# Half-height passes in pairs for channels 128 to 191 of a mixer's products

## The chip, the cores and the metric

The kernel runs on one core of a Trainium2 chip. The metric is the device time of one execution in microseconds; the median of three runs of the kernel before is 541.29 us (540.13 to 543.96).

## The reference

The input is 8 images of 3 x 224 x 224 and 8 texts of 128 tokens with 192 channels. Each image is cut into 27 x 27 overlapping patches of 16 x 16 (step 8) and embedded to 192 channels; with a class token and the text there are 730 + 128 = 858 tokens an image. Then two layers are added to the stream, each on its layer norm:

```python
h = tok(x); h = concatenate([h, txt], axis=1)
h = h + attn(layernorm(h))   # the mixer
h = h + ffn(layernorm(h))    # 64 experts, soft dispatch and combine
```

The mixer, of which only this output is used:

```python
a = x @ W1 + b1                       # 192 -> 384
g = silu(x @ W2 + b2)                 # 192 -> 384
a = silu(causal_conv4(a) + conv_b)    # four taps along the tokens, each channel by itself
output = a * g @ Wf + bf              # 384 -> 192
```

The expert layer normalises tokens and `phi`, forms logits of tokens against 64 slots, takes a softmax over tokens (dispatch) and over slots (combine), runs each slot through its expert's two products (192 -> 768 -> 192) with a gelu between, and combines. All inputs and outputs are fp32.

The products x @ W1 and x @ W2 are what the change touches. They have a contraction of 192 channels, which is 128 and 64 more.

## The kernel before

One program drives the engines, each with its own instruction list and semaphores between them. Four lists matter here: TensorE (`pe`), ScalarE (`act`), VectorE (`dve`), GpSimd (`pool`). SyncE (`sp`) issues most transfers.

**Stages.** The mixer stage runs over the 8 images, one after the other, from about 29 to 330 us. On TensorE an image's turn is: six calls of `mixer_in` (channel tiles c = 0, 1, 2 of 128 of the 384; for each the convolution's product, gate = 0, and then the gate's, gate = 1), with transposes of the image before (`turn2`, L563) between some; the turned logits of the image before (`logits_turned`, L584, two column tiles of 64); the next image's patch embedding (`embed`, L493), with small products of the image before between its parts (L592, L597, L602, L609, L613); the mixer's output product (`mixer_out`, L544) and the next image's transposes (`turn1`, L506 and L507). The order is written out by hand in the loop over b. After the last image comes the expert stage (`first`, L770, and `second`, L796) over the weights of 64 experts, 71 MB of 1152 KB transfers into 14 slots of SBUF. Slots 0 to 3 are filled early; the others as buffers of the mixer stage fall free over them; from unit 14 on a slot is loaded again when TensorE has used it (`w_spent`). The last product (L825) combines.

**The precision of `mixer_in`.** TensorE runs the mixer's input products as fp32r. To keep accuracy, x and the weights are split in a high and a low part. XH2 and XL2 hold the normed tokens, transposed, channels on partitions; index 0 of their second dimension is channels 0 to 127, index 1 is channels 128 to 191, which lie twice: on partitions 0 to 63 and again on 64 to 127 (made by `twice` on GpSimd). W0H and W0L are the weights of channels 0 to 127, high and low. WRS holds channels 128 to 191: the high part on partitions 0 to 63 and the low part on 64 to 127. So one full-height pass of WRS against XH2[:, 1] gives high times high and low times high at once. Per piece of the tokens there are five passes: W0H, W0L, WRS against XH2, then W0H, WRS against XL2. The 858 tokens are two pieces, `PIECES`: 512 in one bank of PSUM and the rest in the next.

**Around it.** `mixer_in` waits for XH2 and XL2, for banks that are free (`mo_used`, `conv_done`), and, as gate of channel tile c > 0, for `g_silu`: ScalarE's silu of the gate of tile c - 1 (`gate_silu`, L888 and L889), since all gates share banks 4 and 5. ScalarE reads a convolution's product in `tap3` (L882), scaled by the last tap, into CV; VectorE adds the other three taps from PSUM (`conv`, L1111) and a correction (L1114); ScalarE takes the silu (L893); GpSimd multiplies with the gate (`gate`), for the last tile of the last image VectorE does (`last_gate`, L1152 and L1154); L544 follows. ScalarE's order is fixed: tap3 of tile 0, table load, gate silu 0, tap3 of tile 1, two X2T copies (L905), conv silu 0, two more copies, gate silu 1, tap3 of tile 2 and so on. VectorE, before an image's convolutions, adds the output product of the image before (`keep_out`, L1122), counts its norm (L1127, L1134, L1138) and writes XN2 (L1146).

`wide(i)` is the view of a product over both banks that ScalarE and VectorE read. Weights are prepared once: ScalarE copies the high parts (W0H, WRS), VectorE subtracts (L1221 for W0L, L1224 for the lower half of WRS). `Wt`, the patch filter, has its own place in SBUF; slots of the expert weights overlay the buffers of the mixer stage, and `free_from` asserts where each slot ends.

Of the kernel before, what the change touches and what calls it, by code (L numbers as in the profile page):

```python
# [20 lines left out]
F32 = mybir.dt.float32  # L21
F32R = mybir.dt.float32r
ALU = mybir.AluOpType
# [5 lines left out]
P = 128  # L29
D = 192  # L30
HALF = D // 2
HID = 384
# [6 lines left out]
SEQ = NIMG + NTXT  # L39
# [3 lines left out]
CH = 3  # L43
# [4 lines left out]
CUT = 512  # L48
# [6 lines left out]
UNIT = 3 * FF  # L55
# [3 lines left out]
SLOT_FREE = 4  # L59
MIXER_AT = 44032  # L60
SLOT_AFTER_EMBED = 8
SLOT_AFTER_MIXER = 11
# [3 lines left out]
EPS_LN = 1e-5  # L66
EPS_L2 = 1e-12
NEVER = -1e30
PIECES = ((0, CUT), (CUT, SEQ))


def now(x):
    return x() if callable(x) else x


def build(nc, xp, txt, wt, tb, cls, pos, w1, w2, chan, wf, bf, phi, scale, ew1, eb1, ew2, eb2, out):
    with ExitStack() as ctx:
# [3 lines left out]
        def sem(name):  # L81
            return ctx.enter_context(nc.semaphore(name))
# [10 lines left out]
        base = (now(nc.sbuf_base) + 31) // 32 * 32  # L93
        end = now(nc.sbuf_usable_end)
        at = [base]

        def here(name, shape, dt=F32, offset=None):
            size = 4
            for n in shape[1:]:
                size *= n  # L100
            start = at[0] if offset is None else offset
            t = nc.alloc_sbuf_tensor_at(name, shape, dt, offset=start)
            if offset is None:
                at[0] += (size + 31) // 32 * 32
            assert start + size <= end, (name, start + size, end)
            return t

        def free_from(slot):
            assert at[0] >= base + slot * UNIT * 4, (slot, at[0] - base)
# [4 lines left out]

        X = here("X", [P, WIDE])
        XD = here("XD", [P, CH, RUN, SPAN])
        Wt = here("Wt", [P, CH, 2, D])
        PB = here("PB", [P, RUN, D])
        XN = here("XN", [P, TILES, 2 * P])
        free_from(SLOT_AFTER_EMBED)  # L120
# [5 lines left out]
        W0L = here("W0L", [P, 2 * HID], F32R, offset=w0_at)  # L126
        W0H = here("W0H", [P, 2 * HID], F32R)
        WRS = here("WRS", [P, 2 * HID], F32R)
        free_from(SLOT_AFTER_MIXER)

        CV = here("CV", [P, CT, SEQ])
# [40 lines left out]
        WR = AG[:, 0, 0:2 * HID]  # L172
# [14 lines left out]
        FLAT = PS[:, :, :].rearrange("p b n -> p (b n)")  # L187

        def bank(i):
            return PS[:, i, :]  # L190

        def wide(i):

            return FLAT[:, i * 512:i * 512 + SEQ]

        def pair(i, rows=P, count=2):

# [25 lines left out]
        pos_ready, w0_high, w0_ready, wr_high, wr_ready = (sem(n) for n in ("pos_ready", "w0_high", "w0_ready", "wr_high", "wr_ready"))  # L223
# [25 lines left out]
        def wait(eng, s, n):  # L249

            if n > 0:
                eng.wait_ge(s, n)
# [69 lines left out]
        with nc.Block() as block:  # L322
# [156 lines left out]
            def _(pe):  # L479
# [30 lines left out]
                def mixer_in(b, c, gate):  # L510

                    first = G_BANK if gate else U_BANK[c]
                    cols = slice(gate * HID + c * P, gate * HID + (c + 1) * P)
                    if c == 0 and not gate:
                        pe.wait_ge(xh2_ready, b * 4 + 4)
                        wait(pe, mo_used, (b - 1) * 4 + 2)
                    if c == 1 and not gate:
                        wait(pe, mo_used, b * 4)
                    if c == 0 and gate:
                        wait(pe, mo_used, (b - 1) * 4 + 3)  # L520
                    if c == 2 and not gate:
                        pe.wait_ge(conv_done, b * CT + 1)
                    if c > 0 and gate:
                        pe.wait_ge(g_silu, b * CT + c)
                    for part, x in ((0, XH2), (1, XL2)):
                        if part:
                            pe.wait_ge(xl2_ready, b * 4 + 4)
                        passes = ((W0H, 0), (W0L, 0), (WRS, 1)) if part == 0 else ((W0H, 0), (WRS, 1))
                        for n, (lo, hi) in enumerate(PIECES):
                            for k, (w, s) in enumerate(passes):  # L530
                                mm = nc.tensor.matmul(bank(first + n)[:, 0:hi - lo], w[:, cols], x[:, s, lo:hi],  # L531
                                                      start=(part == 0 and k == 0), stop=(part == 1 and k == 1))
                    mm.then_inc(g_done if gate else u_done, 1)

                def mixer_out(b, q):
# [99 lines left out]
                for c in range(CH):  # L635
# [3 lines left out]
                    for t in range(FIRST):  # L639
                        for r in range(2):  # L640
                            a, j = divmod(r * GRID + t, RUN)
                            mm = nc.tensor.matmul(bank(FIRST_BANK[t])[0:ROWS, 0:D], XD[:, c, j, a:a + ROWS], Wt[:, c, r, :],
                                                  start=(c + r == 0), stop=(c + r == CH))
# [8 lines left out]
                for s in range(2):  # L652
                    mm = nc.tensor.matmul(bank(S_BANK)[0:HALF, 0:EXP], ones[0:HALF, 0:HALF], PSQ[:, s, :], start=(s == 0), stop=(s == 1))
# [7 lines left out]
                for b in range(B - 1):  # L661
                    before, after = b > 0, True
                    s = b - 1
                    mixer_in(b, 0, 0)
                    mixer_in(b, 0, 1)
                    mixer_in(b, 1, 0)
                    if before:
                        turn2(s, 0)
# [49 lines left out]
                s = last - 1  # L718
# [98 lines left out]
                for j in range(B // 2):  # L817
                    for q in range(4):

                        _, t0, count = LAST[q]  # L820
                        wait(pe, o_ready, (j - 1) * 8 + 4 + q + 1 if j > 0 else 0)
                        for k in range(count):
                            for h in range(2):
                                rows = slice(h * EXP, h * EXP + EXP)
                                mm = nc.tensor.matmul(bank(h * 4 + q)[:, k * D:(k + 1) * D], CTt[rows, j, (t0 + k) * P:(t0 + k + 1) * P], YB[rows, j, :],  # L825
                                                      start=True, stop=True)
                                if k == count - 1:
                                    mm.then_inc(o_done[h], 1)

            @block.scalar  # L830
            def _(act):
# [46 lines left out]
                def tap3(b, c):  # L878

                    act.wait_ge(u_done, b * CT + c + 1)  # L880
                    wait(act, ag_ready, 2 * ((b - 1) * CT + c + 1))
                    nc.scalar.activation(CV[:, c, :], wide(U_BANK[c]), ACT.Identity, scale=CHAN[:, c, TAPS - 1:TAPS]).then_inc(last_tap, 1)  # L882

                def gate_silu(b, c):
                    act.wait_ge(g_done, b * CT + c + 1)
                    wait(act, mo_done, b * 4)
                    bias = CHAN[:, c, TAPS + 2:TAPS + 3]
                    nc.scalar.activation(AG[:, c, 0:RUN * ROWS].rearrange("k (t p) -> k t p", t=RUN), tiles_of(wide(G_BANK)), ACT.Silu, bias=bias)  # L888
                    nc.scalar.activation(AG[:, c, tile_cols(RUN)], wide(G_BANK)[:, NIMG:SEQ], ACT.Silu, bias=bias).then_inc(g_silu, 1)  # L889
# [50 lines left out]
                nc.scalar.activation(W0H[:, :], W0[:, :], ACT.Identity).then_inc(w0_high, 1)  # L940
                nc.scalar.activation(WRS[:, :], WR, ACT.Identity).then_inc(wr_high, 1)
                act.wait_ge(eps_ready, 1)
# [121 lines left out]
            def _(dve):  # L1064
# [156 lines left out]
                nc.vector.tensor_tensor(W0L[:, :], W0[:, :], W0H[:, :].bitcast(F32), ALU.subtract).then_inc(w0_ready, 1)  # L1221
                shift1(0, slice(0, FIRST), first_root, first_rstd)
                dve.wait_ge(wr_high, 1)
                nc.vector.tensor_tensor(WRS[P // 2:P, :], WR[P // 2:P, :], WRS[P // 2:P, :].bitcast(F32), ALU.subtract).then_inc(wr_ready, 1)  # L1224
                dve.wait_ge(in_const, N_CONST)
                nc.vector.tensor_tensor(PSQ[:, :, :], PHI[:, :, :], PHI[:, :, :], ALU.mult).then_inc(phi_sq, 1)
                dve.wait_ge(in_txt0, 16)
# [28 lines left out]
                for b in range(B - 1):  # L1256
                    before, after = b > 0, True
                    s = b - 1
# [94 lines left out]
                s = last - 1  # L1353
# [101 lines left out]
```

## Time and profile before

| | before |
|---|---|
| median of 3 runs | 541.29 us |
| the profiled execution, whole | 543.6 us |
| its span, first to last instruction | 541.8 us |
| mean granted TensorE clock | 0.939 |
| TensorE busy | 461.3 us (85%), 2980 matmuls |
| VectorE, ScalarE, GpSimd busy | 289.1, 215.5, 161.2 us |
| matmul records of L531 | 480 (48 calls of ten) |
| matmuls of L531, mean | 363 to 393 ns |

Busy times are shares of the span; matmuls overlap, and a record lasts longer than the distance to the next start, so the cost of a matmul in a sequence is read from the distance of starts. A granted clock of 1.00 is 2.4 GHz, 0.50 is 1.2 GHz. An fp32 product that isn't fp32r (L493, L544, L602, L825 and others) leaves two records.

### The profile page before, as it was taken

The page shows a single profiled execution, that of the slowest core. Times are in us where ns is not written, and L with a number is a line of the kernel's source. Part 1 is how long each engine was busy: PE and PEld are TensorE (multiplying, and loading weights), DVE is VectorE, ACT ScalarE, POOL GpSimd, SP SyncE. Part 2 cuts the span into 40 slices and gives each one's busy share as a digit, 9 for nine tenths or more (in the row PEclk, how much of TensorE's full clock was granted, in tenths as well). Part 3 has the DMA queues.
Part 4 walks back from the last instruction along what each step waited for, and adds up shares of the span by engine and source line. Part 5 has one row for each costly group of instructions (what it writes and reads, how often), then busy time and mean ns, then how long its engine had stood idle before and what let it go on. Part 6 is the DMA issues. An engine that isn't in the chain of part 4 may idle for free.

```text
span 541.8 us, 7736 instructions
## 1 busy us (share of the span) xinstructions
PE 461.3 (85%) x2980; PEld 352.5 (65%) x2980; DVE 289.1 (53%) x760; ACT 215.5 (40%) x357; POOL 161.2 (30%) x183
## 2 busy tenths in 40 slices
PE   5679999999999999999999999998687664757861
PEld 5669878988988989979979988853121221212461
DVE  0776595795785795785796787552010110101263
ACT  2446564674684584684583683331000100000000
POOL 4365513513513522532531330033303023030300
PEclk9979999999999999999999997999778889888988
DMA  6890200200200200200000376449999999999447
GB/s 197 276 396 3 88 1 0 88 1 1 87 2 1 87 1 0 87 2 0 2 0 1 113 306 281 175 170 400 407 412 401 422 397 414 409 393 408 171 146 246
DMA packets 23055, 94.69 MB, mean 175 GB/s; under 512 B 4143, under 2 KB 7984, under 8 KB 18026
## 3 DMA queue, kind: packets, MB, share of 16 engines
q1 hardware_dynamic: 19186, 90.43, 43.1%
q10 hardware_dynamic: 1784, 3.36, 2.0%
q0 software_dynamic: 2048, 0.41, 0.4%
q8 instruction: 23, 0.38, 0.3%
q14 instruction: 14, 0.11, 0.1%
HBM read 88.51 MB, written 5.27 MB: 173 GB/s over the span
## 4 chain that ended last, share of the span: by engine, by line
PE 53%; DMA 20%; DVE 13%; ACT 5%; issue 4%; SPq 3%; ACTq 0%; POOL 0%; DVEq 0%
DMA STAGE<-in_ew 17%; PE PS L493 16%; PE PS L531 9%; PE PS L544 9%; PE PS L770 3%; DVE CV L1111 3%; DMA XN<-in_cls 2%; PE PS L609 2%; PE PS L584 2%; PE PS L825 2%; PE PS L796 2%; DVE XN L1146 2%; SPq L276 1%; DVE H L1417 1%; DVE XS L1242 1%
## 5 line engine op out<-in xcount | busy, mean ns | idle before, releaser
L493 PE MATMUL PS<-Wt,XD 128*122 128x192 f32 x528 | 90.9, 328 | 0.0
L493 PEld LDWEIGHTS PS<-Wt,XD 128*122 128x122 f32 x528 | 85.0, 185 | 5.6 <-issue 4.9
L1111 DVE SCALAR_TENSOR_TENSOR CV<-PS,CHAN,CV 128x857 f32<-128x857 f32 (+2 forms) x72 | 79.8, 1108 | 5.6 <-ACT CV L882 3.7
L441 POOL TENSOR_TENSOR AG<-AG,CV 128x732 f32<-128x732 f32 x23 | 48.9, 2124 | 102.7 <-ACT CV L893 102.7
L770 PE MATMUL PS<-STAGE,XPD 128*32 128x384 f32 x384 | 54.9, 610 | 23.5 <-DMA STAGE<-in_ew 23.5
L1329 DVE COPY HS<-PS 128x384 f32<-128x384 f32 x8 | 4.5, 558 | 117.3 <-PE PS L770 117.3
L796 PE MATMUL PS<-STAGE,HG 128*32 128x384 f32 x384 | 52.4, 566 | 15.9 <-DMA STAGE<-in_ew 14.8
L299 POOL DMA_DIRECT2D YB<-YS x56 | 30.1, 545 | 114.0 <-ACT YS L1041 114.0
L544 PE MATMUL PS<-Wf,AG 128*122 128x192 f32 (+1 forms) x336 | 61.6, 336 | 1.3 <-DVE AG L1154 1.3
L544 PEld LDWEIGHTS PS<-Wf,AG 128*122 128x122 f32 (+1 forms) x336 | 56.0, 192 | 1.6 <-DVE AG L1154 1.5
L770 PEld LDWEIGHTS PS<-STAGE,XPD 128*32 128x32 f32 x384 | 16.3, 134 | 57.9 <-DMA STAGE<-in_ew 33.6
L796 PEld LDWEIGHTS PS<-STAGE,HG 128*32 128x32 f32 x384 | 16.0, 124 | 48.3 <-DMA STAGE<-in_ew 23.6
L531 PE MATMUL PS<-XH,W0H 128*128 128x512 f32 x96 | 37.8, 393 | 4.9 <-ACT AG L889 4.3
L451 POOL COPY XD<-X 128x762 f32<-128x762 f32 x14 | 21.9, 1595 | 50.3 <-PE PS L493 50.2
L531 PE MATMUL PS<-XH,W0L 128*128 128x512 f32 x96 | 35.2, 367 | 0.0
L531 PE MATMUL PS<-XH,WRS 128*128 128x512 f32 x96 | 35.2, 366 | 0.0
L531 PE MATMUL PS<-XL,W0H 128*128 128x512 f32 x96 | 34.9, 364 | 0.0
L531 PE MATMUL PS<-XL,WRS 128*128 128x512 f32 x96 | 34.7, 363 | 0.0
L1041 ACT ACTIVATE YS<-PS 128x384 f32<-128x384 f32 x7 | 3.4, 491 | 67.9 <-PE PS L796 67.9
L1036 ACT ACTIVATE HS<-PS 128x384 f32<-128x384 f32 x8 | 3.9, 491 | 65.6 <-PE PS L770 65.6
L1070 DVE TENSOR_TENSOR H<-PS,PB 122x384 f32<-122x384 f32 x24 | 13.1, 547 | 28.2 <-PE PS L493 28.2
L893 ACT ACTIVATE CV<-CV,CB 128x858 f32<-128x858 f32 x24 | 24.2, 1010 | 6.9 <-DVE CV L1114 6.3
(144 smaller groups left out, 799.2 us busy)
## 6 DMA issues: line engine op xcount, KB each, us to landing
STAGE<-in_ew SPq DMA_DIRECT2D x63, 1152.0 KB, 21.5
X<-in_xp SPq DMA_DIRECT2D x7, 1134.0 KB, 6.3
out<-H SPq DMA_DIRECT2D x4, 504.0 KB
out<-H ACTq DMA_DIRECT2D x4, 504.0 KB
STAGE<-in_ew SPq DMA_DIRECT2D x2, 576.0 KB, 18.2
YB<-YS POOLq DMA_DIRECT2D x56, 6.0 KB, 5.2
X<-in_xp SPq DMA_DIRECT2D x1, 753.5 KB, 7.4
H<-in_txt SPq DMA_DIRECT2D x1, 672.0 KB, 6.5
```

The costliest lines, as they stand in the source:

```text
L299: eng.dma_start(YB[n:n + EXP + 1:EXP, :, :], YS[TILE * p + B * k:TILE * p + B * k + B, g % 2, k * D:(k + 1) * D]).then_inc(sent, 16)
L441: nc.gpsimd.tensor_tensor(img, img, tiles_of(CV[:, c, :]), ALU.mult).then_inc(ag_ready, 1)
L451: nc.gpsimd.tensor_copy(XD[:, c, :, :], src).then_inc(xd_ready, 1)
L493: mm = nc.tensor.matmul(bank(E_BANK[q])[0:ROWS, k * D:(k + 1) * D], XD[:, c, j, a:a + ROWS], Wt[:, c, r, :], start=(c + r == 0), stop=(c + ...
L531: mm = nc.tensor.matmul(bank(first + n)[:, 0:hi - lo], w[:, cols], x[:, s, lo:hi], start=(part == 0 and k == 0), stop=(part == 1 and k == 1))
L544: mm = nc.tensor.matmul(bank(O_BANK[q])[0:rows, k * D:(k + 1) * D], AG[:, c, tile_cols(t)], Wf[:, c, :], start=(c == 0), stop=(c == CT - 1))
L584: mm = nc.tensor.matmul(bank(S_BANK)[h * EXP:(h + 1) * EXP, :], PHN[0:rows, k, :], X2T[0:rows, k, t0:t0 + 4, :].rearrange("k t p -> k (t p)"),
L770: mm = nc.tensor.matmul(bank(H_BANK + n)[TILE * p:TILE * p + TILE, 0:HID], XPD[:, g % 2, p, c, :], STAGE[:, (u + p) % SLOTS, at:at + HID], ...
L796: mm = nc.tensor.matmul(bank(Y_BANK + g % 2)[TILE * p:TILE * p + TILE, 0:2 * D], HG[:, j, 2 * B * p:2 * B * p + TILE], w, start=(j == 0), ...
L893: nc.scalar.activation(CV[:, c, :], CV[:, c, :], ACT.Silu, bias=CB2[:, c, :]).then_inc(c_silu, 1)
L1070: nc.vector.tensor_tensor(H[0:ROWS, b, 2 * q:2 * q + 2, :], src, PB[0:ROWS, 2 * q:2 * q + 2, :], ALU.add).then_inc(emb_used, 1)
L1111: nc.vector.scalar_tensor_tensor(out=cv[:, d:SEQ], in0=wide(U_BANK[c])[:, 0:SEQ - d], scalar=CHAN[:, c, k:k + 1], in1=cv[:, d:SEQ], op0=AL ...
```

## The change

The tokens are cut into near halves, 430 and the rest, instead of 512 and the rest. The first piece now lies at the end of its bank (from column 82, `SKIP`), so that `wide(i)` stays one contiguous range. WRS holds the high part of channels 128 to 191 on both halves of the partitions, and a new buffer WRL holds their low part on both. The passes over channels 128 to 191 use 64 partitions: piece 0 partitions 0 to 63, piece 1 partitions 64 to 127, with `tile_position` 0 and 64 of the rows, one right behind the other, into two banks. Three such pairs (WRS and WRL against XH2, WRS against XL2) stand where four full-height matmuls of WRS stood. A call has 12 matmuls instead of 10. On VectorE the one subtraction runs over 128 partitions instead of 64. Wt moves to the place of expert slot 4, which is loaded once the embedding is done, and makes room for WRL.

```diff
-PIECES = ((0, CUT), (CUT, SEQ))
+PIECES = ((0, 430), (430, SEQ))
+SKIP = CUT - PIECES[0][1]
+WT_AT = SLOT_FREE * UNIT * 4
...
-        Wt = here("Wt", [P, CH, 2, D])
+        Wt = here("Wt", [P, CH, 2, D], offset=base + WT_AT)
+        assert WT_AT + CH * 2 * D * 4 <= MIXER_AT
...
+        WRL = here("WRL", [P, 2 * HID], F32R)
+        at[0] = max(at[0], base + SLOT_AFTER_MIXER * UNIT * 4)
...
-            return FLAT[:, i * 512:i * 512 + SEQ]
+            return FLAT[:, i * 512 + SKIP:i * 512 + SKIP + SEQ]
...
-                        passes = ((W0H, 0), (W0L, 0), (WRS, 1)) if part == 0 else ((W0H, 0), (WRS, 1))
                         for n, (lo, hi) in enumerate(PIECES):
-                            for k, (w, s) in enumerate(passes):
-                                mm = nc.tensor.matmul(bank(first + n)[:, 0:hi - lo], w[:, cols], x[:, s, lo:hi],
-                                                      start=(part == 0 and k == 0), stop=(part == 1 and k == 1))
+                            at = SKIP * (1 - n)
+                            for k, w in enumerate((W0H, W0L) if part == 0 else (W0H,)):
+                                nc.tensor.matmul(bank(first + n)[:, at:at + hi - lo], w[:, cols], x[:, 0, lo:hi], start=(part == 0 and k == 0), stop=False)
+
+                        for w in (WRS, WRL) if part == 0 else (WRS,):
+                            for n, (lo, hi) in enumerate(PIECES):
+                                rows, at = slice(n * (P // 2), (n + 1) * (P // 2)), SKIP * (1 - n)
+                                mm = nc.tensor.matmul(bank(first + n)[:, at:at + hi - lo], w[rows, cols], x[rows, 1, lo:hi], start=False, stop=(part == 1),
+                                                      tile_position=(n * (P // 2), 0))
                     mm.then_inc(g_done if gate else u_done, 1)
...
-                nc.vector.tensor_tensor(WRS[P // 2:P, :], WR[P // 2:P, :], WRS[P // 2:P, :].bitcast(F32), ALU.subtract).then_inc(wr_ready, 1)
+                nc.vector.tensor_tensor(WRL[:, :], WR, WRS[:, :].bitcast(F32), ALU.subtract).then_inc(wr_ready, 1)
```

## Rows read from the trace of the kernel before

**Rows 1.** The page, part 4: the chain that ended last, by line.
```profile
DMA STAGE<-in_ew 17%; PE PS L493 16%; PE PS L531 9%; PE PS L544 9%; PE PS L770 3%; DVE CV L1111 3%; DMA XN<-in_cls 2%; PE PS L609 2%; PE PS L584 2%; PE PS L825 2%; PE PS L796 2%; DVE XN L1146 2%; SPq L276 1%; DVE H L1417 1%; DVE XS L1242 1%
```

**Rows 2.** Stretches: length, PE, PEld, DVE, ACT, POOL busy, clock, DMA share, GB/s.
```profile
149.00:188.00 39.00, 39.00 (x241) 34.87 (x240) 29.09 (x75) 25.75 (x42) 14.82 (x13) 1.00 0.09 31
354.00:520.00 166.00, 119.25 (x879) 46.05 (x880) 22.49 (x100) 13.59 (x27) 34.66 (x65) 0.87 0.91 360
```

**Rows 3.** TensorE's timeline, image 3, second call: start, length, instruction.
```profile
151.06 0.40 PE L531 MATMUL PS<-XH,W0H 128*128 128x512 f32 x1
151.30 0.40 PE L531 MATMUL PS<-XH,W0L 128*128 128x512 f32 x1
...
153.02 0.40 PE L531 MATMUL PS<-XH,W0H 128*128 128x512 f32 x1
```

**Rows 4.** TensorE's timeline, image 1, full-height and 64-row products in turn.
```profile
89.34 2.11 PE L493 MATMUL PS<-Wt,XD 128*122 128x192 f32 x12
91.29 0.27 PE L597 MATMUL PS<-ident,MX 128*64 128x128 f32 x1
91.40 2.11 PE L493 MATMUL PS<-Wt,XD 128*122 128x192 f32 x12
93.44 0.43 PE L602 MATMUL PS<-DM,ones 64*128 64x64 f32 x2
93.80 4.16 PE L493 MATMUL PS<-Wt,XD 128*122 128x192 f32 x24
97.90 1.51 PE L609 MATMUL PS<-XN,DT 128*64 128x192 f32 x14
```

**Rows 5.** The weight loads' timeline at L597 and at L602.
```profile
91.13 0.11 PEld L597 LDWEIGHTS PS<-ident,MX 128*64 128x64 f32 x1
...
93.44 0.29 PEld L602 LDWEIGHTS PS<-DM,ones 64*128 64x128 f32 x2 [0.23 <-issue]
```

**Rows 6.** One group of L825, 64-row operands of both halves: matmuls, loads.
```profile
525.39 2.55 PE L825 MATMUL PS<-YB,CTt 64*128 64x192 f32 x28 [1.04 <-DVE H L1417]
...
525.39 2.25 PEld L825 LDWEIGHTS PS<-YB,CTt 64*128 64x128 f32 x28 [1.34 <-DVE H L1417]
```

**Rows 7.** TensorE's timeline, fifth and sixth calls of images 2 and 3.
```profile
117.96 0.48 PE L531 MATMUL PS<-XH,W0H 128*128 128x512 f32 x1
...
120.58 0.50 PE L531 MATMUL PS<-XH,W0H 128*128 128x512 f32 x1 [0.42 <-ACT AG L889]
120.92 0.40 PE L531 MATMUL PS<-XH,W0L 128*128 128x512 f32 x1
...
158.40 0.48 PE L531 MATMUL PS<-XH,W0H 128*128 128x512 f32 x1
...
160.44 0.45 PE L531 MATMUL PS<-XH,W0H 128*128 128x512 f32 x1
```

**Rows 8.** TensorE's waits: total us, times, longest.
```profile
PE PS L531 <- ACT AG L889: 4.3, 6, 2.1
```

**Rows 9.** The chain of waits in order of time, image 2.
```profile
120.28 0.26 ACT AG L889
```

**Rows 10.** The chain of waits in order of time, image 7.
```profile
319.28 0.99 ACT CV L882
...
326.67 4.20 PE PS L544 x12
```

**Rows 11.** TensorE's timeline, image 0: first call, end of third, fourth.
```profile
29.43 0.77 PE L531 MATMUL PS<-XH,W0H 128*128 128x512 f32 x1 [0.61 <-ACT XH L876]
...
37.83 0.32 PE L531 MATMUL PS<-XL,WRS 128*128 128x346 f32 x1
40.28 0.50 PE L531 MATMUL PS<-XH,W0H 128*128 128x512 f32 x1 [2.12 <-ACT AG L889]
```

**Rows 12.** VectorE's two subtractions: count, duration in ns, start, form.
```profile
L1224 DVE TENSOR_TENSOR WRS<-AG,WRS x1: 955/955/955, 21.7 to 21.7; 64x768 fp32r<-64x768 f32 x1
...
L1221 DVE TENSOR_TENSOR W0L<-W,W0H x1: 925/925/925, 20.5 to 20.5; 128x768 fp32r<-128x768 f32 x1
```

## The prediction

> **What bounds the kernel now.** I read the chain of waits first. By line it gives 17% of the span to the expert weights' transfers and 16%, 9% and 9% to three TensorE lines of the mixer stage, L531 among them [rows 1]. The view by stretches separates the two regimes: from 149 to 188 us TensorE is busy for all of its 39.00 us at full clock and the DMA engines for 9% of the time, while from 354 to 520 us the DMA engines are busy 91% and TensorE has gaps [rows 2]. So up to about 350 us TensorE sets the pace, and the expert stage behind it is a stream of transfers whose slots come free by TensorE's work. That stream can't start earlier or catch up, so time won or lost in the mixer stage moves the end by the same amount. The change edits L531 in the mixer stage; hence its timeline, instruction by instruction.
>
> **One call of the mixer's product now.** `mixer_in` issues ten matmuls, five on 512 columns and five on 346. A wide one is followed after 0.24 us, and the whole call takes 153.02 - 151.06 = 1.96 us for 5 x 858 columns, 0.457 ns a column [rows 3]. There are 6 calls an image, 48 in all.
>
> **Term 1, fewer columns.** Two of five full-height passes go. A full pass of both pieces costs 0.457 x 858 = 0.392 us, so -0.784 us a call. Three half-height passes come, each a pair of 430 columns. If the two of a pair stream side by side, a pair takes 0.197 us and the three 0.59; net -0.19 us a call. Does the trace show such pairs? L825 has 64-row operands in the upper and lower half of the partitions by turns. Its 28 matmul records of 192 columns span 2.55 us, less 0.32 for the last one's own length: 13 steps of a pair in 2.23, less 0.10 for the first weights, 0.164 us a step [rows 6]. A single full-height record of 192 columns takes (91.29 - 89.34) / 12 = 0.163 us [rows 4]. So two half-height ones cost what one full-height one does, and I take 0.197. The lower bound is the same; the upper one, both in sequence, is 0.394, or +0.59 us a call. L825 multiplies plain fp32 at twice the time a column, so it shows the pairing but not at the fp32r rate. The Trainium skill ("TensorE: Matmul & The Clock Gate", section "Measured speedup vs the span model") gives four quarter-height tiles a measured 3.07 times instead of 4; if a pair lost in that proportion, an estimate of 0.26 us instead of 0.197, a call would cost 0.18 more and the forecast would be some 8 us higher. L825 shows no such loss, and the sum goes by L825.
>
> **Term 2, going from full height to half and back.** This is what decides. L597 and L602 are both short products between long runs of L493, both with a semaphore wait. L597 is full height. Twelve L493 from 89.34 end their streaming at 91.29, and it starts at 91.29: no loss; its weights were loaded from 91.13, while L493 still ran [rows 4, 5]. L602 has 64 rows. Twelve L493 from 91.40 end at 91.40 + 12 x 0.1625 = 93.35, but it starts at 93.44, 0.09 late, and its weight load starts at 93.44 too, after 0.23 us idle that the profile puts on "issue", not on a semaphore [rows 4, 5]. Back again: 24 L493 from 93.80 should end at 97.70; L609 (another tile shape) starts at 97.90. Of these 0.20 us, 0.09 are L609's own change of shape and 0.11 the first L493's weights loaded in the open [rows 4]. L531 after a stop shows the load in fp32r: 120.58 to 120.92 is 0.34 where 0.235 is 512 columns by the rate above, 0.105 [rows 7]. So a change of height costs 0.09 + 0.11 = 0.20 us in either direction. A new call has full, half, full, half, and then full of the next: four changes, 0.80 us. After the sixth call of images 1 to 6 the next work is L584, which changes tile shape already; one change less. Bounds of a change: 0.09 if the weights load ahead after all; 0.27 if the old matmul must leave the array altogether (its record, 0.32, less 0.16 streamed) and the load follows. L602 and L609 are the nearest rows, so 0.20.
>
> **Sum of a call:** -0.19 + 0.80, some **+0.60 us** on TensorE: some 2.56 instead of 1.96.
>
> **What covers it.** In image 2 the chain of waits runs through VectorE's and ScalarE's work on norm and convolution into the gate's silu (from 120.28), and that lets the sixth call start at 120.58, later than TensorE was ready [rows 9]. The fifth call there takes 120.58 - 117.96 = 2.62, against 160.44 - 158.40 = 2.04 in image 3 without a stop: 0.58 lost, where the idle shown is 0.42 [rows 7]. TensorE's waits on that silu are 4.3 us in 6, of which one is 2.1 (image 0) [rows 8]; the other five lose 2.2 and, as idle counts only from the recorded end, 0.16 after the streaming, 5 x 0.16 more: 3.0 us. A slower TensorE first eats these.
> - Images 1 to 6: 6 x (6 x 0.60 - 0.20) = 20.4, less 3.0: 17.4 us.
> - Image 0: TensorE ends call three at about 38.0 (a narrow matmul from 37.83) and stands until 40.28 [rows 11]. That hides the first three calls' 1.8 us, and a little over, since the first runs at the lower clock (0.77 us for the record that is 0.48 in image 3) [rows 11, 7]; 0.1 left. Three calls follow in the open: 1.9 us.
> - Image 7: ScalarE reads the fifth call's result from 319.28, as soon as it stands, and from there runs the convolution chain that lets L544 start at 326.67 [rows 10]. Five calls count, 3.0 us; the sixth lies beside that chain.
>
> Together 22.3, say **+22 us**. The full-width subtraction on VectorE at the start costs nothing: L1224 takes 955 ns for 64 partitions of 768 elements from 21.7 us on, L1221 925 ns for 128 partitions, and TensorE starts L531 at 29.43, held by ScalarE's copy XH; should it lengthen, 6 us hide it [rows 12, 11]. Another place of Wt moves no transfer (the slot over it is loaded after all embedding); the offset in PSUM leaves the reads as long as they were. With these at nothing, no further DMA or wait is added.
>
> The profiled execution has 541.8 us of span and 543.6 in all; the sum against it gives 565.6. The median of the runs is 2.3 lower, 541.3, so I forecast 541.3 + 22 = **563 us**.
>
> **Rivals.**
> - *The weights run ahead through a change of height.* A change costs 0.09, a call +0.17, and after the cover about 5 us in all remain: 546. For it: in L825 the loads of both halves go on beside matmuls, at 0.08 us a record [rows 6]. Against: a full-height pass occupies both halves, and L602's load did not start [rows 5]. The Trainium skill ("TensorE: Matmul & The Clock Gate", section "The mechanism" of its part on packing) has weight loads pulled ahead of running matmuls where the row groups don't conflict; by that alone loads inside a half-height group would be hidden, and whether one crosses a change of height no row shows but L602's. Chance 0.06.
> - *The change of height is free* (other side: not slower). L602's delay would then be its own wait on VectorE's diagonal. Each call wins 0.19, but in images 1, 2, 4, 6 only the sixth counts, as the silu chain is the bound (0.8 in all); images 3 and 5 yield up to 0.3 more each before they meet that chain (1.0), images 0 and 7 some 0.7: -2.5 us, **539**. It decides below 0.19 / 4 = 0.05 us a change. Against: L609 shows the same 0.09 in the same place, and L602's idle is put on no semaphore. Chance 0.06.
> - *The pairs don't run side by side in fp32r.* A call costs 0.60 + 0.59 = 1.19; the added 0.59 in 44 calls (without three of image 0 and the last) makes 26 us more: **589**. For it: L825's columns come at half the rate, so a second result a cycle into the accumulators isn't shown. Against: its pairs lose nothing at all. Chance 0.08.
> - The forecast's case has 0.80.
>
> **How the numbers follow.** With 0.27 a change, a call costs 0.88 and the sum is some 34 us: 575. With 0.15 it is 0.40 and some 13 us: 554. The forecast's own range is 554 to 574. Down to 553 and up to 575 it leaves out the three rivals, 0.20 together. Changes under 1% (5.4 us) can't be told from none by this measurement. Faster by over 1% needs under 535.9, below even the free case, 0.02. Within 1% (to 546.7) lie the free case and most of the first rival, 0.09. Slower takes 0.89.
>
> **What would show it.** In the timeline after: a call of about 2.56 us with 12 records; the second of each pair starting within 0.01 us of the first, and pair to pair 0.197; around each change 0.09 more and a first matmul 0.11 longer; weight loads at these places not ahead. The silu stops of images 1 to 6 gone, about 3.4 us longer from image to image where there was no stop, and the expert stage as before but later. I am wrong if loads run ahead of a change of height, if a pair takes 0.39, or if the granted clock falls during the mixer calls.

## The result and the profile after

The kernel after takes 562.2 us in the median, against 542.5 before; the ratio is 1.036 (95% interval 1.033 to 1.039), so it is slower, by 19.7 us. The forecast was +22 us and 563 us. One of the five executions, at 571.3 us, counts as slow and is left out of the ratio. The profiled execution took 566.05 us, against 543.6 us before. The same program timed a second time, beside three experiments, gave 567.4 us and 1.044 (1.040 to 1.048); what the traces show of that scatter is part of what follows.

The page of the kernel after, its span, its engines and its chain of waits:

```profile
span 564.3 us, 7928 instructions
...
PE 488.6 (87%) x3076; PEld 340.0 (60%) x3076; DVE 290.4 (51%) x760; ACT 215.8 (38%) x357; POOL 160.7 (28%) x183
...
PE 68%; DMA 19%; issue 4%; DVE 3%; SPq 3%; ACT 1%; ACTq 0%; POOL 0%; DVEq 0%
DMA STAGE<-in_ew 17%; PE PS L498 15%; PE PS L536 13%; PE PS L554 10%; PE PS L541 9%; PE PS L780 3%; PE PS L573 2%; DMA XN<-in_cls 2%; PE PS L619 2%; PE PS L594 2%; PE PS L806 2%; PE PS L835 2%; SPq L281 1%; PE PS L511 1%; DVE H L1427 1%
...
L536 PE MATMUL PS<-XH,W0H 128*128 128x430 f32 x96 | 41.0, 427 | 0.6 <-ACT XH L886 0.6
```

The chain by engine in the kernel before:

```profile
PE 53%; DMA 20%; DVE 13%; ACT 5%; issue 4%; SPq 3%; ACTq 0%; POOL 0%; DVEq 0%
```

`mixer_in` is now L536 (full height) and L541 (half height): 13% and 9% of the chain, where L531 had 9% [rows 1]. VectorE's 13% of the chain became 3%: the silu stops [rows 8, 9] are gone, and the one wait left on a call is the first image's 0.6 us on XH.

One call, the third of image 2, in TensorE's timeline of the kernel after (start, length, instruction), to be read against [rows 3]:

```profile
120.65 0.47 PE L536 MATMUL PS<-XH,W0H 128*128 128x430 f32 x1
120.95 0.36 PE L536 MATMUL PS<-XH,W0L 128*128 128x430 f32 x1
121.15 0.36 PE L536 MATMUL PS<-XH,W0H 128*128 128x428 f32 x1
121.35 0.35 PE L536 MATMUL PS<-XH,W0L 128*128 128x428 f32 x1
121.64 0.47 PE L541 MATMUL PS<-XH,WRS 64*128 64x430 f32 x2
121.94 0.35 PE L541 MATMUL PS<-XH,WRL 64*128 64x428 f32 x2
122.22 0.65 PE L536 MATMUL PS<-XL,W0H 128*128 128x430 f32 x2
122.81 0.46 PE L541 MATMUL PS<-XL,WRS 64*128 64x430 f32 x2
123.20 1.08 PE L573 MATMUL PS<-ident,XN 128*96 128x128 f32 x8
```

The call takes 123.20 - 120.65 = 2.55 us. Within one height the step is 0.20 us (120.95, 121.15, 121.35). Into the half height it is 0.29 (121.35 to 121.64), 0.09 more, and the first pass after a change takes 0.30 (121.64 to 121.94), 0.10 more. Two matmuls of a pair ("x2") last 0.35 us together, as long as one: they run side by side. The weight loads of the same stretch:

```profile
121.15 0.19 PEld L536 LDWEIGHTS PS<-XH,W0L 128*128 128x128 f32 x1
121.63 0.19 PEld L541 LDWEIGHTS PS<-XH,WRS 64*128 64x128 f32 x2 [0.29 <-issue]
121.74 0.19 PEld L541 LDWEIGHTS PS<-XH,WRL 64*128 64x128 f32 x2
122.22 0.30 PEld L536 LDWEIGHTS PS<-XL,W0H 128*128 128x128 f32 x2 [0.29 <-issue]
```

WRL's load starts while WRS's pair still runs; the loads at 121.63 and 122.22 start only with their own matmul, after idle put on "issue": the mark of L602 in [rows 5], now at each change of height.

### The profile page after: what moved, and what is told of

The parts are those of the page before. It is cut to its first block, busy times and chain, and to the rows that moved or that the text cites. A ratio compares the mean times of both kernels' runs of the same rounds, so it can differ in the third digit from the quotient of the medians.

```text
span 564.3 us, 7928 instructions
## 1 busy us (share of the span) xinstructions
PE 488.6 (87%) x3076; PEld 340.0 (60%) x3076; DVE 290.4 (51%) x760; ACT 215.8 (38%) x357; POOL 160.7 (28%) x183
## 4 chain that ended last, share of the span: by engine, by line
PE 68%; DMA 19%; issue 4%; DVE 3%; SPq 3%; ACT 1%; ACTq 0%; POOL 0%; DVEq 0%
DMA STAGE<-in_ew 17%; PE PS L498 15%; PE PS L536 13%; PE PS L554 10%; PE PS L541 9%; PE PS L780 3%; PE PS L573 2%; DMA XN<-in_cls 2%; PE PS L619 2%; PE PS L594 2%; PE PS L806 2%; PE PS L835 2%; SPq L281 1%; PE PS L511 1%; DVE H L1427 1%
## 5 line engine op out<-in xcount | busy, mean ns | idle before, releaser
L1121 DVE SCALAR_TENSOR_TENSOR CV<-PS,CHAN,CV 128x857 f32<-128x857 f32 (+2 forms) x72 | 79.8, 1108 | 25.9 <-ACT CV L892 24.2
L780 PE MATMUL PS<-STAGE,XPD 128*32 128x384 f32 x384 | 54.8, 606 | 23.4 <-DMA STAGE<-in_ew 23.4
L554 PE MATMUL PS<-Wf,AG 128*122 128x192 f32 (+1 forms) x336 | 61.7, 337 | 1.3 <-DVE AG L1164 1.3
L554 PEld LDWEIGHTS PS<-Wf,AG 128*122 128x122 f32 (+1 forms) x336 | 56.1, 192 | 1.6 <-DVE AG L1164 1.5
L780 PEld LDWEIGHTS PS<-STAGE,XPD 128*32 128x32 f32 x384 | 16.2, 132 | 57.9 <-DMA STAGE<-in_ew 33.8
L536 PE MATMUL PS<-XH,W0H 128*128 128x430 f32 x96 | 41.0, 427 | 0.6 <-ACT XH L886 0.6
L536 PE MATMUL PS<-XH,W0L 128*128 128x430 f32 x96 | 35.9, 374 | 0.0
L536 PE MATMUL PS<-XL,W0H 128*128 128x430 f32 x96 | 33.1, 428 | 0.0
L892 ACT ACTIVATE CV<-PS,CHAN 128x858 f32<-128x858 f32 x24 | 23.4, 975 | 24.1 <-PE PS L541 18.2
L875 ACT ACTIVATE XN<-H,SMALL 128x192 f32<-128x192 f32 x56 | 25.5, 534 | 2.8 <-DVE SMALL L1101 2.3
```

Source lines behind the costliest of these rows:

```text
L536: nc.tensor.matmul(bank(first + n)[:, at:at + hi - lo], w[:, cols], x[:, 0, lo:hi], start=(part == 0 and k == 0), stop=False)
L554: mm = nc.tensor.matmul(bank(O_BANK[q])[0:rows, k * D:(k + 1) * D], AG[:, c, tile_cols(t)], Wf[:, c, :], start=(c == 0), stop=(c == CT - 1))
L780: mm = nc.tensor.matmul(bank(H_BANK + n)[TILE * p:TILE * p + TILE, 0:HID], XPD[:, g % 2, p, c, :], STAGE[:, (u + p) % SLOTS, at:at + HID], ...
L875: nc.scalar.activation(XN[:, t, 0:D], H[:, b, t, :], ACT.Identity, bias=nm1[:, t:t + 1], scale=rs1[:, t:t + 1]).then_inc(norm1, 1)
L1121: nc.vector.scalar_tensor_tensor(out=cv[:, d:SEQ], in0=wide(U_BANK[c])[:, 0:SEQ - d], scalar=CHAN[:, c, k:k + 1], in1=cv[:, d:SEQ], op0=AL ...
```

## The experiments

**Two changes of height a call.** All full-height passes first, then the three pairs.

```diff
-                    for part, x in ((0, XH2), (1, XL2)):
...
+                    pe.wait_ge(xl2_ready, b * 4 + 4)
+                    for k, (w, x) in enumerate(((W0H, XH2), (W0L, XH2), (W0H, XL2))):
+                        for n, (lo, hi) in enumerate(PIECES):
...
+                    for k, (w, x) in enumerate(((WRS, XH2), (WRL, XH2), (WRS, XL2))):
+                        for n, (lo, hi) in enumerate(PIECES):
```

> The kernel after with each call's passes regrouped: six full-height matmuls (W0H and W0L against XH2, W0H against XL2), then the three half-height pairs. Two changes of height a call instead of four, the same streaming. Theory (a change costs 0.19 us, about 0.09 late start and 0.10 weights in the open): a call of 2.54 - 2 x 0.19 = 2.16 us; 3.14 us an image longer than before becomes some 1.0, of which the silu stops hide part; the whole some 8 to 10 us above before minus cover, near 547, and about 14 us below the kernel after. Rival (the changes are free and the half-height matmuls themselves are slow, 0.30 us a pair): a call stays at 2.54 and the time at 562. Rival (the cost is a matter of the number of matmuls, 12 instead of 10): also 562.

Measured: 551.6 us, 1.017 (1.013 to 1.020). The second call of image 3 in its timeline:

```profile
154.07 0.67 PE L534 MATMUL PS<-XH,W0H 128*128 128x430 f32 x2
154.57 0.55 PE L534 MATMUL PS<-XH,W0L 128*128 128x430 f32 x2
154.96 0.56 PE L534 MATMUL PS<-XL,W0H 128*128 128x430 f32 x2
155.46 0.46 PE L538 MATMUL PS<-XH,WRS 64*128 64x430 f32 x2
155.76 0.36 PE L538 MATMUL PS<-XH,WRL 64*128 64x430 f32 x2
155.95 0.36 PE L538 MATMUL PS<-XL,WRS 64*128 64x430 f32 x2
156.24 0.47 PE L534 MATMUL PS<-XH,W0H 128*128 128x430 f32 x1
```

156.24 - 154.07 = 2.17 us for the same twelve matmuls: 0.38 less than 2.55 for two changes fewer, 0.19 each, and pair to pair is 0.19 (155.76 to 155.95). Both rivals fall. The total is 4 us over the 547 expected. The view of waits shows where: the edit moved the wait for XL2 to the head of the call.

```profile
PE PS L534 <- DVE XL L1108: 4.2, 5, 1.4
```

**Full height in place of the pairs** (the result adds the high and low parts of channels 128 to 191 twice).

```diff
-                                mm = nc.tensor.matmul(..., w[rows, cols], x[rows, 1, lo:hi], start=False, stop=(part == 1),
-                                                      tile_position=(n * (P // 2), 0))
+                                mm = nc.tensor.matmul(..., w[:, cols], x[:, 1, lo:hi], start=False, stop=(part == 1))
```

> The kernel after with its three half-height pairs made six full-height matmuls on the same columns; it then adds high parts twice and low parts twice. No change of height inside or between calls, but 20% more columns than before: 12 matmuls of 430 or 428 columns. Theory: 12 x 0.197 = 2.36 us a call, 0.18 less than the kernel after although it streams 1.29 us worth of columns where the kernel after streams 0.59; together some 6 to 8 us below the kernel after, near 555. Rival (the cost lies in the extra matmuls and not in the height): no less than the kernel after, 562 or more.

Measured: 558.1 us, 1.028 (1.023 to 1.032), 4 us below the kernel after in its first timing. A call of image 3 runs from 157.88 to 160.25 in its timeline, 2.37 us:

```profile
157.88 0.36 PE L536 MATMUL PS<-XH,W0H 128*128 128x430 f32 x1
...
159.86 0.56 PE L541 MATMUL PS<-XL,WRS 128*128 128x430 f32 x2
160.25 0.38 PE L572 MATMUL PS<-ident,XN 128*96 128x128 f32 x2
```

Streaming a third more than the kernel after, without a change of height, is faster than the pairs. The number of matmuls isn't the cost. The total missed the 6 to 8 us expected against the first timing's median; between the two profiled executions it is 564.3 - 556.6 = 7.7 us of span.

**The cut into near halves alone**, on the kernel before.

```diff
-PIECES = ((0, CUT), (CUT, SEQ))
+PIECES = ((0, 430), (430, SEQ))
+SKIP = CUT - PIECES[0][1]
...
-                                mm = nc.tensor.matmul(bank(first + n)[:, 0:hi - lo], w[:, cols], x[:, s, lo:hi],
+                                mm = nc.tensor.matmul(bank(first + n)[:, SKIP * (1 - n):SKIP * (1 - n) + hi - lo], w[:, cols], x[:, s, lo:hi],
```

> The kernel before with the cut of the tokens alone: 430 and 428 instead of 512 and 346, the same ten full-height matmuls, the product placed from column 82 of its bank. Theory: 10 x 0.197 = 1.96 us a call as before, 541 to 543 in all. Rival (the shorter pieces or the shifted place cost VectorE's or ScalarE's reads, or the wide matmuls were cheaper a column): VectorE's convolution steps longer than 1108 ns on average and a time over 547.

Measured: 542.9 us, 1.0015 (0.9993 to 1.0036). The third call of image 3 takes 157.27 - 155.31 = 1.96 us. VectorE's convolution step has a median of 1109 ns, against 1108 before. The rival falls.

**Both matmuls of a pair on one half.**

```diff
-                                rows, at = slice(n * (P // 2), (n + 1) * (P // 2)), SKIP * (1 - n)
+                                rows, at = slice(0, P // 2), SKIP * (1 - n)
...
-                                                      tile_position=(n * (P // 2), 0))
+                                                      tile_position=(0, 0))
```

> The kernel after with both matmuls of each pair on partitions 0 to 63, tile position 0; same result, same number of matmuls and changes of height. Theory (the pair streams side by side only because its halves differ): a pair takes 0.39 instead of 0.20, a call 2.54 + 0.59 = 3.13 us, and the whole 44 x 0.59 = 26 us more than the kernel after, near 588. Rival (two half-height matmuls also overlap on one half, or the pair gains nothing today): 562.

Measured: 604.9 us, 1.114 (1.110 to 1.119). In its timeline at image 3:

```profile
184.05 0.47 PE L536 MATMUL PS<-XH,W0H 128*128 128x430 f32 x1
...
184.75 0.36 PE L536 MATMUL PS<-XH,W0L 128*128 128x428 f32 x1
185.03 0.66 PE L541 MATMUL PS<-XH,WRS 64*128 64x430 f32 x2
185.53 0.55 PE L541 MATMUL PS<-XH,WRL 64*128 64x430 f32 x2
...
187.18 0.42 PE L573 MATMUL PS<-ident,XN 128*96 128x128 f32 x2
```

The pair at 185.53 lasts 0.55 us where it lasted 0.35, and the call 187.18 - 184.05 = 3.13, as worked out: side by side is worth 0.58 us a call, and it comes from the two halves. The step into the half height is 0.28 us here too (184.75 to 185.03), so that price belongs to the height and not to the alternation of the two halves. The total is 17 us above the 588 expected. Between the profiled executions 12.2 us of the excess lie ahead of image 1 (85.56 against 73.32 us), where three calls in the open would give 1.8: in image 0 the clock stays at 1.2 GHz beyond 60 us (below).

**One change of height a call.** As in the first experiment, with the order of the groups reversed in two gate calls.

```diff
+                    groups = [(((W0H, XH2), (W0L, XH2), (W0H, XL2)), 0), (((WRS, XH2), (WRL, XH2), (WRS, XL2)), 1)]
+                    if gate and c != 1:
+                        groups.reverse()
```

> The kernel after with each call's passes in two groups (six full-height matmuls, three half-height pairs) and the order of the groups reversed in the gate calls of channel tiles 0 and 2, so that neighbouring calls meet in the same height. Changes of height an image: one inside each of six calls, and one into the transposes after calls 3 and 4, of which only 0.13 us shows. Theory: 6 x 0.19 + 2 x 0.13 = 1.40 us lost against 6 x 0.19 = 1.16 gained by the fewer columns, +0.25 us an image, hidden in the images with a silu stop: 542 to 545, same as before within 1%, while the half-height pairs are all still there. A call with one change takes 1.96 us. Rival (half-height work itself is slow or needs the order of the change): 547 or more.

Measured: 545.1 us, 1.004 (1.001 to 1.006), at the upper edge of what was expected. It has the stops on XL of the first experiment (4.3 us in 5).

**The same, with the wait for XL2 ahead of its own pass.**

```diff
-                    pe.wait_ge(xl2_ready, b * 4 + 4)
...
+                            if x is XL2:
+                                pe.wait_ge(xl2_ready, b * 4 + 4)
```

> As the kernel with one change of height a call, but the wait for XL2 stands ahead of the pass that reads XL2 (third of its group) and no longer at the start of the call, where TensorE lost 4.3 us in 5 waits on VectorE's XL. Theory: those stops go, about 0.7 us in each of four images; 545.1 - 2.9 = 542 us, within 0.5% of before: one change of height a call costs as much as the fewer columns bring. Rival (something else in the regrouped order costs the 0.4%): 545 again.

Measured: 544.8 us, 1.004 (1.002 to 1.007). The stops on XL are gone, but not the 2.9 us: in this trace the silu stops came back in their place (3.5 us in 3), and from the first call of image 3 to that of image 4 it takes 39.36 us against 39.08 before. That is +0.28, and +0.25 was worked out. In images 2, 4 and 6 it is 40.44, 40.23 and 40.23 against 40.45, 40.25 and 40.24, so there the silu chain is the bound. The start of image 1 is 1.9 us later than before (69.53 against 67.68): this execution has a second stretch at 1.2 GHz, from about 41 to 44 us, and its fourth call takes 3.61 us against 2.08. Such a second stretch is also in the traces of the cut alone (39 to 46 us), which has no half-height pass, of one change with the early wait and of two changes with the late one. Two calls, from 150.87 and from 152.92, in its timeline:

```profile
152.22 0.47 PE L540 MATMUL PS<-XH,WRS 64*128 64x430 f32 x2
...
152.92 0.36 PE L540 MATMUL PS<-XH,WRS 64*128 64x428 f32 x2
153.12 0.35 PE L540 MATMUL PS<-XH,WRL 64*128 64x428 f32 x2
153.31 0.36 PE L540 MATMUL PS<-XL,WRS 64*128 64x430 f32 x2
153.60 0.67 PE L540 MATMUL PS<-XH,W0H 128*128 128x430 f32 x2
```

Between the two calls (152.92) there is no change, and pairs follow at 0.20.

**Two changes, with the later wait.** The same edit on the first experiment.

> As the kernel with two changes of height a call, with the same later wait for XL2. Theory: the step from one to two changes a call costs 0.19 us in each open call, about 0.9 us an image; the stops on XL go here too: 551.6 - 2.9, near 549, and 6 to 7 us above the kernel with one change. Rival (the regrouped calls are bound by the stops on XL and the changes run beside them): the same as the kernel with one change.

Measured: 548.0 us, 1.009 (1.005 to 1.012), 3.2 us above one change and not 6 to 7. I had miscounted: only three boundaries an image gain a change (first to second, second to third, fifth to sixth call), since the other calls are followed by transposes or the turned logits either way. 3 x 0.19 = 0.57, and image 3 takes 39.91 us against 39.36, 0.55 more. The rival falls.

**All of the change but the half height** (ten full-height matmuls; WRS adds high parts twice and leaves low ones out).

```diff
-                        for w in (WRS, WRL) if part == 0 else (WRS,):
+                        for w in (WRS,):
...
-                                mm = nc.tensor.matmul(..., w[rows, cols], x[rows, 1, lo:hi], start=False, stop=(part == 1),
-                                                      tile_position=(n * (P // 2), 0))
+                                mm = nc.tensor.matmul(..., w[:, cols], x[:, 1, lo:hi], start=False, stop=(part == 1))
```

> All of the change but the half height: near halves, WRS and WRL made over 128 partitions, Wt in its new place, and ten full-height matmuls a call, of which those of WRS add high parts twice and leave the low ones out. Theory: the rest of the change costs nothing, 1.96 us a call and a time within 0.3% of before. Rival (the wider subtraction, or the other place of Wt and the slots over it, cost something): over 1 us more than before at the start of the first call, or a later start of the experts.

Measured: 543.8 us, 1.0012 (0.9988 to 1.0036). The first call starts at 29.36 us, the output product of the last image (L553 here) at 326.75, as before (29.43 and 326.67). The wider subtraction and Wt's place cost nothing.

**Image 0 at full height, the others with pairs** (parts added twice in image 0).

```diff
-                                rows, at = slice(n * (P // 2), (n + 1) * (P // 2)), SKIP * (1 - n)
+                                rows, at = slice(n * (P // 2), (n + 1) * (P // 2)) if b > 0 else slice(0, P), SKIP * (1 - n)
...
-                                                      tile_position=(n * (P // 2), 0))
+                                                      tile_position=(n * (P // 2), 0) if b > 0 else None)
```

> The kernel after, but in image 0 alone the three pairs of each call are six full-height matmuls (parts added twice there); images 1 to 7 as in the kernel after. In the traces so far the clock is at 1.2 GHz over image 0's first calls for 10 us (before), 10 (all full height), 14 (two changes), 20 (after) and 41 us (both of a pair on one half). Theory (how early the clock rises follows from how full the array is, and the half-height calls delay it): the low stretch is about 10 us again, and image 0's sixth call starts some 3 to 4 us earlier than in the kernel after. Rival (the length of the low stretch is chance): it is 20 us or anything else here, and the whole differs from the kernel after by no more than its scatter.

Measured: 561.8 us, 1.035 (1.032 to 1.039).

**The kernel after again**, on the same chip and in the same rounds.

> The kernel after, unchanged, timed beside the other three on the same chip. Theory: ratio 1.036 as measured, each call 2.54 us from image 1 on; the low stretch of the clock at image 0 shows how much of the 2.5 us between the prediction of image 0 (+1.9) and its trace (+5.0) is of that execution only. If the stretch is 20 us again, a delay of the clock by half-height work stands; if it is 10, the profiled execution was an unlucky one.

Measured: 567.4 us, 1.044 (1.040 to 1.048). The view by stretches, 36 to 48 us and then 48 to 66 (columns as in [rows 2], the clock third from the right), of the kernel before:

```profile
36.00:48.00 12.00, 9.88 (x53) 8.69 (x52) 10.35 (x19) 9.50 (x13) 4.12 (x4) 1.00 0.31 132
```

the kernel after:

```profile
36.00:48.00 12.00, 12.00 (x38) 6.56 (x38) 7.80 (x15) 6.49 (x9) 2.50 (x2) 0.57 0.25 105
48.00:66.00 18.00, 18.00 (x107) 16.14 (x106) 7.86 (x21) 7.93 (x11) 7.10 (x6) 1.00 0.01 1
```

the kernel after again:

```profile
36.00:48.00 12.00, 12.00 (x34) 6.68 (x35) 8.06 (x16) 5.95 (x8) 2.74 (x3) 0.50 0.25 105
48.00:66.00 18.00, 18.00 (x98) 15.19 (x97) 6.17 (x12) 6.54 (x12) 5.01 (x4) 0.92 0.01 1
```

image 0 at full height:

```profile
36.00:48.00 12.00, 10.18 (x53) 9.43 (x52) 9.56 (x17) 8.73 (x12) 3.31 (x3) 1.00 0.27 112
```

both of a pair on one half:

```profile
36.00:48.00 12.00, 12.00 (x28) 7.16 (x27) 5.37 (x13) 5.29 (x7) 0.35 (x1) 0.50 0.29 119
48.00:66.00 18.00, 18.00 (x44) 12.11 (x45) 6.29 (x8) 5.20 (x8) 6.22 (x5) 0.51 0.00 0
```

two changes of height a call, and then one change with the later wait:

```profile
36.00:48.00 12.00, 11.08 (x61) 7.80 (x60) 10.17 (x18) 8.55 (x12) 3.89 (x4) 0.96 0.31 126
```

```profile
28.00:36.00 8.00, 7.39 (x32) 5.96 (x31) 6.69 (x5) 2.38 (x3) 7.76 (x7) 0.63 1.00 417
36.00:48.00 12.00, 9.19 (x47) 6.69 (x46) 8.71 (x17) 8.14 (x11) 2.70 (x3) 0.86 0.26 107
```

In all of them the clock falls to 1.2 GHz ahead of the first call, where TensorE waits. It is back at 2.4 GHz after 10 us before and after 7 with image 0 at full height, but after 20 and 27 us in the two executions after, and 41 on one half. The sixth call of image 0 starts at 45.1 us with image 0 at full height, at 49.3 and 51.4 in the two executions after.

Half height alone isn't what holds the clock back. The four regrouped kernels run the same half-height pairs in image 0, and their clock is back at 34 to 37 us: after 13.7 us with two changes, and after 10.2 in each of the other three, as before (10.2). What the three late traces share, four changes of height a call, is a candidate; no run regroups the passes in image 0 alone. How long the low level lasts also differs between two executions of one kernel (20 and 27 us), and each other kernel has one trace.

In totals, image 0 at full height is 5.6 us below the kernel after of the same rounds, and the six calls' own saving is at most 6 x 0.18 = 1.1 of it; against the first timing of the kernel after (562.2) it is only 0.4 us below.

## Why the prediction was right, and where it wasn't

- **Term 1, the columns.** Pairs run side by side in fp32r as L825's did in fp32: 0.20 us a pair. On one half they lose it. The Trainium skill ("TensorE: Matmul & The Clock Gate", section "Measured speedup vs the span model") has four quarter-height tiles at 3.07 times instead of 4; two halves in this trace lose nothing of that kind. Right.
- **Term 2, the change of height.** Worked out 0.20 us (0.09 late start, 0.11 open weights); measured 0.19 (0.09 and 0.10), and two changes fewer took 0.38 us off a call. Right in size and mechanism, and the rival of weights that run ahead falls: the loads at the changes start with their own matmul. The free change falls too. One reading needs care: L597 has the same 64 weight columns as L609 and lost nothing [rows 4, 5], so L609's 0.09 isn't the price of a narrower shape. L609 names a column position (`tile_position`), and L597 doesn't.
- **The sum of a call.** 2.56 worked out, 2.53 to 2.56 measured where another call follows. Two side sums of the prediction are 1 us off by their own terms: 0.15 a change gives some 14 us (555), and the rival at 0.09 some 4 us (545).
- **Calls around the transposes: mis-sized.** I charged a full change out of every call. Calls behind the transposes (L573) or behind the small products ahead of an image's first call (L641) lose less: such a call had part of its weights in the open already before (its first step was 0.32 us, where 0.235 is streaming). Images that had no silu stop grew by 3.14 us and not 3.4. The first matmuls of images 3 and 4, before and then after:

```profile
149.02 0.48 PE L531 MATMUL PS<-XH,W0H 128*128 128x512 f32 x1
188.10 0.50 PE L531 MATMUL PS<-XH,W0H 128*128 128x512 f32 x1
```

```profile
158.56 0.45 PE L536 MATMUL PS<-XH,W0H 128*128 128x430 f32 x1
200.78 0.46 PE L536 MATMUL PS<-XH,W0H 128*128 128x430 f32 x1
```

- **The cover.** 3.0 us worked out; 6 x 3.14 = 18.8 less the 15.7 by which images 1 to 6 grew is 3.2. Right. Images 1 to 6 together: 17.4 forecast, 15.7 measured.
- **Image 0: mis-sized, +1.9 forecast, +5.6 measured** at the start of image 1 (73.32 against 67.68), of which 5.0 stand at its sixth call (49.28 against 44.30). The term took the time at the low clock from before and had it end there. It lasted 20 us in place of 10, and calls at that level take 4.4 us (33.78 to 38.18), not 2.55. By an estimate from the second trace's steps of 0.36 us (43.40 to 43.76) and its call of 4.41 us (42.88 to 47.29), 4.41 - 9 x 0.36 leaves some 0.3 us a change at the low clock. I had named a falling clock among what would make me wrong, and gave it no term.
- **Image 7.** From its first call to L554's start it is 22.3 us (328.99 to 351.28) against 19.0 before: +3.3, with 3.0 forecast.
- **The expert stage moves as a block.** From L780's first matmul to L835's it is 162.2 us, before 162.1; in every experiment it is 161.7 to 162.4. That step holds to 0.4 us.
- **The end.** From L835 on the kernel after took 22.7 us against 25.1, and I had no term for it. The first group of the last product is the larger part: 3.78 us before, at the low clock, and 2.20 after, in the chain of waits. The other traces scatter from 21.9 to 24.6 us there without regard to the half-height passes (21.9 for the cut alone, 24.6 for full height), so I put it down to the execution.

5.6 to the start of image 1, 15.7, 3.3, 0.3 from there to the last product, and -2.4 make the 22.5 us between the two spans, where 22.3 was worked out. That the two agree so closely is luck: image 0 was 3.7 us too low, and the overcharged boundaries and the end, 1.7 and 2.4, had the opposite sign. The median is only 19.7 us up: the other three executions in the first timing's ratio took 561.3 to 562.2 us, at a mean granted clock of 0.950 to 0.953 against 0.937 in the profiled one. They left no trace, so it isn't shown where they gained.

## What to carry to other kernels

A change of TensorE's tile height costs about 0.19 us here, which is some 415 columns of fp32r streaming (0.19 / 0.457 ns); splitting off half-height passes pays here only if each group of them saves more than the two changes around it. Count the changes, not the columns: four a call lost 3.6%, and with the same twelve matmuls in one group and neighbouring calls in mirrored order it was 0.4%, so even at one change a call the saving of 0.19 us is just eaten. Such a price can be read from a trace in advance, at a product of another height between long runs of one form, as L602 here: compare the start with count times step.

## What the hardware showed that I had not expected

The clock came back later after the start-up wait in the kernel after: low for 20.5 and 27.3 us against 10.2, and for 41.0 with both of a pair on one half, although TensorE counts as busy for all of 36 to 48 us there and for 9.88 of 12 in the kernel before, where the clock was full. In these traces the busy time of the page thus doesn't tell when the clock rises. With the same half-height pairs in one group a call the low level lasted 10.2 to 13.7 us, so how the passes are ordered matters, or chance does.

The clock also fell a second time, for 3.4 to 6.8 us around the fourth call of image 0, in four of the twelve traces, one of them without any half-height pass. Part of the scatter from one timing to the next (1.036 and 1.044) may come from here; the executions that would show it were not traced. What exactly in the calls of the kernel after holds the clock back was not separated.
